# A d2 conv and mixture-of-experts kernel: router norm and residual sum read from PSUM, slot numbers cast by ScalarE

**Profiler page.** How to read it: one execution, slowest core, us unless ns; L and a number is a source line. 1 busy time by engine, 2 the same in 40 slices (tenths; PEclk the granted TensorE clock), 3 DMA queues, 4 the chain that set the end, 5 groups by cost and what they waited for, 6 DMA issues and landing times.

```text
span 1002.2 us, 10464 instructions
## 1 busy us (share of the span) xinstructions
PE 615.2 (61%) x3032; PEld 447.7 (45%) x3032; DVE 570.4 (57%) x1034; ACT 318.6 (32%) x520; POOL 466.8 (47%) x364
## 2 busy tenths in 40 slices
PE   1585868568667666554248888873776734555511
PEld 0354546446455444443136566552565633433300
DVE  3358597996775858685435656653656543323311
ACT  1425343304442615100035454552313202322300
POOL 0067789797858596898500000005667430000065
PEclk9878778658686767555569999996778856556555
DMA  6254353531645323420044554510000003343311
GB/s 254 57 132 99 94 127 84 160 103 41 156 117 126 109 71 88 99 63 0 15 163 147 172 168 144 167 49 17 14 18 19 13 9 96 90 108 85 81 34 35
DMA packets 79927, 90.75 MB, mean 91 GB/s; under 512 B 54782, under 2 KB 60158, under 8 KB 79870
## 3 DMA queue, kind: packets, MB, share of 16 engines
q1 hardware_dynamic: 75328, 84.68, 31.3%
q0 software_dynamic: 4096, 4.20, 1.8%
q10 hardware_dynamic: 446, 1.20, 0.3%
HBM read 37.67 MB, written 14.61 MB: 52 GB/s over the span
## 4 chain that ended last, share of the span: by engine, by line
issue 25%; PE 22%; POOL 21%; DVE 13%; SPq 8%; ACT 7%; DMA 4%; POOLq 0%; DVEq 0%; ACTq 0%
POOL sb_acc L1342 9%; POOL sb_yg L1373 5%; POOL xs L1354 4%; SPq L408 3%; PE ps_pa L476 2%; DVE sb_prod L1074 2%; PE ps_t L511 2%; PE ps_t L578 2%; PE ps_pb L596 2%; DVE sb_hats L1151 2%; PE ps_c L469 2%; ACT sb_hats L851 2%; PE ps_c L497 2%; POOL sb_rs L1381 1%; SPq L404 1%
## 5 line engine op out<-in xcount | busy, mean ns | idle before, releaser
L1342 POOL TENSOR_TENSOR sb_acc<-sb_acc,sb_prod 128x1024 f32<-128x1024 f32 x128 | 301.6, 2383 | 54.0 <-DVE sb_prod L1074 53.5
L1373 POOL DMA_INDIRECT sb_yg<-ys,sb_jdx x64 | 61.5, 960 | 325.1 <-DMA ys<-sb_yt 307.1
L1074 DVE TENSOR_TENSOR sb_prod<-ps_t,sb_hy 128x1024 f32<-128x1024 f32 x128 | 153.6, 1216 | 60.6 <-PE ps_t L511 37.6
L511 PE MATMUL ps_t<-sb_vbd,sb_hx 128*128 128x256 f32 x576 | 139.7, 389 | 76.1 <-DVE sb_prod L1074 68.4
L511 PEld LDWEIGHTS ps_t<-sb_vbd,sb_hx 128*128 128x128 f32 x576 | 109.5, 267 | 107.8 <-DVE sb_prod L1074 78.2
L1354 POOL DMA_INDIRECT xs<-sb_xr,sb_idx x64 | 63.9, 998 | 24.0 <-issue 15.4
L1204 DVE TENSOR_TENSOR sb_hid<-ps_t,sb_hid 114x512 f32<-114x512 f32 x69 | 46.5, 687 | 44.6 <-ACT sb_hid L872 40.9
L497 PE MATMUL ps_c<-sb_dwT,sb_omx 128*128 128x256 f32 x144 | 54.6, 537 | 22.5 <-DVE sb_hats L1060 18.9
L872 ACT ACTIVATE sb_hid<-ps_t 114x512 f32<-114x512 f32 x69 | 41.1, 598 | 46.1 <-PE ps_t L579 46.1
L497 PEld LDWEIGHTS ps_c<-sb_dwT,sb_omx 128*128 128x128 f32 x144 | 36.2, 268 | 32.0 <-issue 26.0
L476 PE MATMUL ps_pa<-sb_ypad,sb_diag 128*64 128x256 f32 x96 | 37.1, 566 | 9.9 <-ACT sb_yrep L778 9.9
(11 more groups left out here) (253 smaller groups left out, 1332.3 us busy)
## 6 DMA issues: line engine op xcount, KB each, us to landing
sb_hx<-sb_hats SPq DMA_DIRECT2D x384, 96.0 KB, 2.2
sb_acc<-in_wcat SPq DMA_DIRECT2D x16, 876.0 KB, 4.5
xs<-sb_x3t SPq DMA_DIRECT2D x16, 512.0 KB, 4.4
sb_yrep<-in_wcat SPq DMA_DIRECT2D x7, 876.0 KB, 4.5
sb_nt<-xs SPq DMA_DIRECT2D x64, 64.0 KB, 2.0
ys<-sb_yt SPq DMA_DIRECT2D x55, 64.0 KB, 2.0
sb_acc<-in_ucat SPq DMA_DIRECT2D x22, 160.0 KB, 2.3
sb_xt<-xs SPq DMA_DIRECT2D x46, 64.0 KB, 2.0
```

What stands on the lines that cost most here:

```text
L511: last = mm(tb[u % 2][:, j * 256:(j + 1) * 256], hx[q % 3][:, j, o:o + P], vbd[n % 2][:, j * 256:(j + 1) * 256], start=True, stop=True)
L1074: v.tensor_tensor(o.rearrange("p (g c q) -> p g c q", g=G, q=H), tb[u % 2][:, :].rearrange("p (g c q) -> p g c q", g=G, q=H), w, ALU.mult) ...
L1342: g.tensor_tensor(acc[n % 2][:, t, :], acc[n % 2][:, t, :], prod[a % 3][:, :], ALU.add).then_inc(s_pool_acc, 1)
L1373: g.indirect_dma_start(out=yg[b][:, t, z, :], out_offset=None, in_=ys[0:NJT[m] * TILE, :], in_offset=bass.IndirectOffsetOnAxis(ap=jdx[m][: ...
```

**Starting point.**

- time, median of 3 runs (lowest to highest): 1004.68 us (1004.22 to 1006.19)
- profiled execution: its time, its span: 1004.01 us, 1002.2 us
- PE busy, share of the span: 615.2 us, 61%
- VectorE (DVE) busy: 570.4 us, 57%
- GpSimd (POOL) busy: 466.8 us, 47%
- ScalarE (ACT) busy: 318.6 us, 32%
- conv stage, 100 to 160 us: PE, DVE, POOL, ACT busy: 45.53, 46.34, 47.33, 23.73 us of 60
- conv stage, 220 to 280 us: PE, DVE, POOL, ACT busy: 42.60, 42.68, 48.53, 23.05 us of 60
- TensorE clock granted, 100 to 400 us: 0.69 to 0.78 of full speed
- wait of POOL for DVE's products (the adds of line 1342), 60 to 460 us: 53.5 us in 23 waits
- wait of PE (line 511) for DVE's products, 60 to 460 us: 62.5 us in 55 waits

**Computes.**

```python
def _L0_conv_ref(x, ...):            # deformable 3x3 convolution, 8 groups, 9 taps
    y = jnp.einsum('nchw,oc->nohw', x, cv1_w) + cv1_b[None, :, None, None]
    ...
    d = _dcn_core(v, off, mask) @ op_w.T
    z = d @ cv2_w.T
    z = (z - bn_m) * (bn_g / jnp.sqrt(bn_v + EPS)) + bn_b
    z = z * jax.nn.sigmoid(z)
    return z.transpose(0, 3, 1, 2)

def _L0_ffn_ref(x, router_w, w1, w2, w3):       # 8 experts, hidden 682
    logits = flat @ router_w.T
    probs = jax.nn.softmax(logits, axis=-1)
    topk_probs, topk_idx = jax.lax.top_k(probs, TOP_K)
    ...                                          # silu(x w1) * (x w3), w2, gated sum

x = x + _L0_conv_ref(_ln_c(x), ...)
t = _to_tokens(x)
t = t + _L0_ffn_ref(_ln_t(t), ...)
x = _from_tokens(t, x)
x = x + _L1_conv_ref(_ln_c(x), ...)              # linear attention, 8 heads
t = _to_tokens(x)
t = t + _L1_ffn_ref(_ln_t(t), ...)               # 16 experts, hidden 128
x = _from_tokens(t, x)
```

**Modification.** Three things. `norm(n, 1)` and its statistics read the tokens of the residual sum from the PSUM tile `pb`, into which TensorE transposes them, and no longer from the SBUF copy `x1t` (ScalarE still makes that copy, and the statistics still wait for it). The activation of z is written back in place to `pb`, the tile `zT` is gone, and the residual sum on VectorE reads it from there. The cast of the slot numbers from f32 to u32 moves from VectorE to ScalarE as an activation with Copy, with a semaphore of its own, for both blocks' routing. The orders in `WEAVE` are changed too, on all five engines; the diff shows their first lines.

```diff
--- before.py
+++ after.py
@@ -37,34 +37,34 @@
...
     "sp": """
-        zzzzzzzzaa aaaapaaaaz zaapzzpaaa zzpaaazzpp ppaaaaaaxx xxxdxdxdxd xdxdxdxdxd xdxdxdxdxd xdxdxdxdxd xddddxxxxx xxxddddxxx
+        zzzzzzzzaa aaaapaaaaz zapazzpaaa zzpaaazzpp ppaaaaaaxx xxxdxdxdxd xdxdxdxdxd xdxdxdxdxd xdxdxdxdxd xddddxxxxx xxxddddxxx
...
     "act": """
-        aaaaaaaaaa aaaaaaaaaa papapaaaap paaaaapapa aapapppppa papaaaaaaa pppaaapapa aaaaaaaaap papaappaaa aaapapaapp papppppppp
-        ppxxuuxxuu xxduuduuxx uudxxuuduu xxuudxxuud uuxxuudxxu uduuxxuudx xuuduuxxuu dxxuuduuxx uudxxuuduu xxuudxxuud uuxxuudxxu
...
+        aaaaaaaaaa aaaaaaaaaa papapaaaap papaaaapap aaapapppaa papaaaaapp papaaapapa paaappapaa apapapaaap papaaapapa paaappappp
+        pppppppppp xxuuxxuuxx duuduuxxuu dxxuuduuxx uudxxuuduu xxuudxxuud uuxxuudxxu uduuxxuudx xuuduuxxuu dxxuuduuxx uudxxuuduu
...
     "dve": """
-        aaaaaaaaat taatattttt tttaaaatat atattttaat ttatptttpt apttaaapta tatapttpaa pttatttttp tttattaaap atatapttpt atpttptptt
...
+        aaaaaaaaat taatattttt tttataaata tatattttaa ttaptttpta pttaaaptat atapttpaap tttatttttp ttataaapta tatapttpta tpttptpttt
...
@@ -189,7 +189,6 @@
         acc = [sb(f"acc{b}", [P, TT, G * GC * H]) for b in range(2)]
         dsum = sb("dsum", [P, TT, C])
         dT = sb("dT", [C, PIX])
-        zT = sb("zT", [C, PIX])
         x1T = sb("x1T", [C, PIX])
 
 
@@ -319,7 +318,7 @@
             "s_dve_x2", "s_pe_xn2", "s_act_xn2", "s_pe_q", "s_pe_k", "s_pe_vv", "s_dve_km", "s_dve_qm", "s_dve_qs", "s_act_k",
             "s_act_v", "s_act_q", "s_pe_kt", "s_act_kt", "s_pe_c", "s_dve_c", "s_dve_qn", "s_pe_qt", "s_act_qt", "s_pe_mm",
             "s_dve_m", "s_pe_at", "s_dve_x3"))
-        s_dve_g, s_dve_rn, s_dve_rt = two("s_dve_g"), two("s_dve_rn"), two("s_dve_rt")
+        s_dve_g, s_dve_rn, s_act_ix, s_dve_rt = two("s_dve_g"), two("s_dve_rn"), two("s_act_ix"), two("s_dve_rt")
         s_gz = two("s_gz")
         s_dve_x4, s_pe_x4, s_act_o = map(sem, ("s_dve_x4", "s_pe_x4", "s_act_o"))
         s_out = two("s_out")
@@ -820,7 +819,7 @@
                 act.wait_ge(s_pe_z, n + 1)
                 if n == 0:
                     act.wait_ge(s_bn, 5)
-                af(zT[:, :], pb[0:C, 0:PIX], ACT.Silu, scale=bns[:, 2:3], bias=bns[:, 3:4]).then_inc(s_act_z, 1)
+                af(pb[0:C, 0:PIX], pb[0:C, 0:PIX], ACT.Silu, scale=bns[:, 2:3], bias=bns[:, 3:4]).then_inc(s_act_z, 1)
 
             def x1(n):
                 act.wait_ge(s_pe_x1t, n + 1)
@@ -837,6 +836,11 @@
                 act.wait_ge(s_pe_lg[m], n + 1)
                 af(lg[m][:, TT * n:TT * n + TT, :], bank_of(n, m)[:, 0:TT * NE[m]].rearrange("p (t e) -> p t e", t=TT),
                    ACT.Copy).then_inc(s_act_lg[m], 1)
+
+            def slots(n, m):
+                act.wait_ge(s_dve_rn[m], n + 1)
+                at = slice(TT * n, TT * n + TT)
+                af(idx[m][:, at, :], slot[m][:, at, :], ACT.Copy).then_inc(s_act_ix[m], 1)
 
             def gates(m):
                 act.wait_ge(s_dve_g[m], 2)
@@ -947,7 +951,7 @@
                 af(outT[n % 2][:, :], pab[n % 2][0:C, 0:PIX], ACT.Copy).then_inc(s_act_o, 1)
 
             steps = {"xn_channels": xn_channels, "cv1": cv1_bias, "values": values, "depthwise": depthwise, "row_distances": row_distances,
-                     "columns": columns, "sampled": sampled, "z": z_silu, "x1": x1, "xf": xf_copy, "logits": logits, "gates": gates,
+                     "columns": columns, "sampled": sampled, "z": z_silu, "x1": x1, "xf": xf_copy, "logits": logits, "slots": slots, "gates": gates,
                      "split": split, "nsplit": nsplit, "mx": mx_high, "up": silu, "mout": mout, "xn2_channels": xn2_copy,
                      "k_exp": k_exp, "v_copy": v_copy, "q_exp": q_exp, "k_tokens": k_tokens, "q_channels": q_channels, "nx": nx_high,
                      "nup": nsilu, "nout": nout, "x4": x4}
@@ -988,7 +992,7 @@
             def source(n, j):
                 if j == 0:
                     return tokens(pa)
-                return (x1t[:, TT * n:TT * n + TT, :], x2t[n % 2], x3t[:, TT * n:TT * n + TT, :])[j - 1]
+                return (tokens(pb), x2t[n % 2], x3t[:, TT * n:TT * n + TT, :])[j - 1]
 
             def stats(n, j):
                 if j == 0:
@@ -1086,7 +1090,7 @@
                 dve.wait_ge(s_act_z, n + 1)
                 if n:
                     dve.wait_ge(s_pe_x1t, n)
-                v.tensor_tensor(x1T[:, :], xT[n % 3][:, :], zT[:, :], ALU.add).then_inc(s_dve_x1, 1)
+                v.tensor_tensor(x1T[:, :], xT[n % 3][:, :], pb[0:C, 0:PIX], ALU.add).then_inc(s_dve_x1, 1)
 
             def bank_of(n, m):
                 return pb if m == 0 else pab[n % 2]
@@ -1120,8 +1124,6 @@
                 dve.wait_ge(s_pool_pk[m], n + 1)
                 at = slice(TT * n, TT * n + TT)
                 v.tensor_reduce(slot[m][:, at, :], pick[m][:, :, :, :], AX, ALU.add).then_inc(s_dve_rn[m], 1)
-                dve.wait_ge(s_dve_rn[m], 2 * n + 1)
-                v.tensor_copy(idx[m][:, at, :], slot[m][:, at, :]).then_inc(s_dve_rn[m], 1)
 
             def gate_tops(m):
                 dve.wait_ge(s_dve_top[m], 3 * B)
@@ -1164,7 +1166,7 @@
                     ins.then_inc(s_dve_rt[m], 1)
                     dve.wait_ge(s_dve_rt[m], done[0])
                 dve.wait_ge(s_dve_rk[m], 2 * B)
-                dve.wait_ge(s_dve_rn[m], 2 * B)
+                dve.wait_ge(s_dve_rn[m], B)
                 step(v.tensor_tensor(cnt[m][:, :], run[m][:, :], ebase[:, 0:e], ALU.subtract))
                 step(v.tensor_tensor(over[m][:, :, :], V(cnt[m][:, :], [[1, e], [0, 8]]), V(thr[:, :], [[0, e], [1, 8]]), ALU.is_gt))
                 step(v.tensor_reduce(ntile[m][:, :], over[m][:, :, :], AX, ALU.add))
@@ -1347,7 +1349,7 @@
                     if m:
                         for b in range(LB):
                             pool.wait_ge(s_ldx[b], 32 * loads(b))
-                pool.wait_ge(s_dve_rn[m], 2 * n + 2)
+                pool.wait_ge(s_act_ix[m], n + 1)
                 pool.wait_ge(s_dve_xn[1 + 2 * m], n + 1)
                 for t in range(TT):
                     for z in range(2):
@@ -1391,7 +1393,7 @@
                 e = NE[m]
                 pool.wait_ge(s_dve_rk[m], 2 * n + 1)
                 if n:
-                    pool.wait_ge(s_dve_rn[m], 2 * n - 1)
+                    pool.wait_ge(s_dve_rn[m], n)
                 g.tensor_tensor(pick[m][:, :, :, :], oh[m][:, TT * n:TT * n + TT, :, :], V(rank[m][:, :, :], [[e, TT], [0, 2], [1, e]]),
                                 ALU.mult).then_inc(s_pool_pk[m], 1)
 
```

More of the change, by code:

```diff
@@ L43 @@
     "pe": """
-        aaaaaaaaaa aaaaattttt atattaaata aaaattatta tttaattttt ttataptaaa paaaaaptta tttapttpta apttttatat ttaaataaaa aptaptttta
-        pttattptpt tpttttttpp ttapttapap ttaaataaaa aptatttata atttpptpat attaaapaaa aapttatpat taatttttaa taaataaaaa ttaptptapt
-        ptpaatttpt tttttaataa ataaaaatta ttpaptptat tptpttpttt tttttttttt ppttptttpp ttptttttpp ppppxxuudd uxuduudddx dududduxud
+        aaaaaaaaaa aaaaattttt atattaaata aaaattattt atttaatttt ttaaptaaap aaaaapttat ttapttptaa ptttttaatt taaataaaaa ptaptttapt
+        ttattptptt ptttatttta aptaaapaaa aapttattta pttptaaptt tttatattta aapaaaaapt attpttatpt paatttpttt tatatttaaa paaaaaptat
+        tpttatptpa atttptttta tatttaaapa aaaaptattp ttatptpatt tptttttttt ptpttpttpp ttptttttpp ppppxxuudd uxuduudddx dududduxud
         udduxddudu dduxududdu xddududdux ududduxddu dudduxudud duxddududd uxududduxd dududduxud udduxddudu dduxududdu xddududdux
@@ L51 @@
     "act": """
-        aaaaaaaaaa aaaaaaaaaa papapaaaap paaaaapapa aapapppppa papaaaaaaa pppaaapapa aaaaaaaaap papaappaaa aaapapaapp papppppppp
-        ppxxuuxxuu xxduuduuxx uudxxuuduu xxuudxxuud uuxxuudxxu uduuxxuudx xuuduuxxuu dxxuuduuxx uudxxuuduu xxuudxxuud uuxxuudxxu
-        uduuxxuudx xuuduuxxuu dxxuuxuduu dheeeeheoo oorroheeee rrheoooorr oheeeerrhe oooorrohee eerrheoooo rrorrxxuxx duxxduxxdu
-        xxduxxuxxu dddxxuxxdu xxuxxudddx xuxxduxxux xudddxxxud hhhhhhhh
+        aaaaaaaaaa aaaaaaaaaa papapaaaap papaaaapap aaapapppaa papapaaaap papaaapapa paaappapaa apapapaaap papaaapapa paaappappp
+        pppppppppp xxuuxxuuxx duuduuxxuu dxxuuduuxx uudxxuuduu xxuudxxuud uuxxuudxxu uduuxxuudx xuuduuxxuu dxxuuduuxx uudxxuuduu
+        xxuudxxuud uuxxuudxxu uduuxxuudx xuuxuduudh eeeeheoooo rrohreeeer rheroooorr ohreeeerrh eroooorroh reeeerrher oooorrorrr
+        rxxuxxduxx duxxduxxdu xxuxxudddx xuxxduxxux xudddxxuxx duxxuxxudd dxxxudhhhh hhhh
         """,
     "dve": """
-        aaaaaaaaat taatattttt tttaaaatat atattttaat ttatptttpt apttaaapta tatapttpaa pttatttttp tttattaaap atatapttpt atpttptptt
-        ttpttptapt aptttpttpp tataaatata tatpaatpat ptttpttapa aaptapatat ttaattattt tpattaaapt apaptatptt tptpttaatt attttttapa
-        aatapatapt tpttpttptp attttttttt ttpttptptt ptpttptptt tttphppppp pxxxuuxxuu xxduuuduxx uudxxuuudu xxuudxxuuu duxxuudxxu
```

(7 more changed lines are left out.)

**Effect.** Change in run time: -3.4%.

The changed kernel takes 971.62 us (968.29 to 972.2, 4 runs) against 1005.43 us for the kernel before in the same comparison: 33.8 us less, a ratio of 0.9657 with a 95% interval of 0.963 to 0.9683. The prediction was 988 us with 975 to 1001 as its range. The direction was right and the size was half.

A forecast was written before the change was run, and what follows sets the result against it. The prediction took GpSimd as the busiest engine of the conv stage, waiting 48 us for VectorE's products. Of 4.2 us freed per image, about 30 us over seven, it counted 17 us as real: 988 us, range 975 to 1001.

The forecast's parts named there:

- the sum: Conv stage: VectorE freed of 2 x 1.21 + 1.18 + 0.62 = 4.2 us per image, about 30 us over seven images.
- VectorE stalls on small instructions that work from SBUF to SBUF while GpSimd adds: Conv stage: such instructions wait for GpSimd's running add, PSUM readers do not; norm 1546 ns from SBUF, 335 from PSUM.
- A bit over half of the freed time is real, 17 us: Conv stage: of about 30 us freed on VectorE, 17 us shorten the kernel, as GpSimd works through queued products during stalls.
- The cast counted like the others, 1.18 us an image: Conv-stage routing: moving the cast to ScalarE frees VectorE of 1.18 us per image; it takes ScalarE some 0.2 us.
- The sum had the residual sum too cheap: Conv stage: residual sum takes 1103 ns, against 0.48 us without GpSimd adds, so 0.62 us is freed per image.
- The changed orders, taken as nothing in the sum and named only as the strongest way to a slower kernel (1012 us): Conv stage: taps delayed behind the previous image's work starve GpSimd and eat the gain, near 1012 us; chance of slower 0.10.
- That changed orders can cost this much: Conv stage, same slower case: delayed taps starve GpSimd longer and eat up the gain, time near 1012 us.
- The cap, that no more than the 48 us of GpSimd's wait for products can come back: Conv stage: GpSimd can't gain back more than the 48 us of 340 it sits idle for VectorE's products.

**Why the prediction was wrong in size.**

**The main cause of the 33.8 us is the new order of the steps, and it had no term in the sum.** (The order is the fixed sequence in which each engine works through the steps of the images.) With the operations of the kernel before and only the orders new, the kernel took 984.0 us, 21.4 us under before. Adding the new operations to the new orders gave the other 12.4 us (984.0 to 971.6). In the old orders the same operations gave 14.6 us (991.8 against 1006.3). So the two parts add up almost without touching one another. Nor did the orders work mainly by shortening VectorE's stalls: with norm and residual sum already reading PSUM, they gave 18.8 us (990.7 to 972.0 us, the cast on VectorE in both).

- *VectorE stalls on small instructions that work from SBUF to SBUF while GpSimd adds: right for the three that were moved.* Read from PSUM, the norm fell from 1546 to 334 ns an instruction and the residual sum from 1103 to 408 ns. It is not every SBUF-to-SBUF instruction: the reduce of the accumulator (`sb_dsum`) took 1210 ns in the kernel before, beside GpSimd's adds or with GpSimd idle. The Trainium skill, page "SBUF — State Buffer", section "Who interferes with whom", says that a cast or tensor_scalar in a two-port mode, or a VectorE instruction with two SBUF inputs, shares a port pair with GpSimd under an exclusive lock. The trace agrees: the 128x32 comparison of two SBUF tensors took 1038 ns on average and 192 ns with one input in PSUM, and the reduce has one input.
- *A bit over half of the freed time is real, 17 us: right in kind, a little large.* With the orders held new, norm, residual sum and cast fell from 14.3 + 8.4 + 8.5 = 31.2 us of VectorE's time over the eight images to 5.3 + 3.3 = 8.6, so 22.6 us were freed (the new orders had already shortened the norm's stalls, from 1427 to 893 ns an instruction) and 12.4 us came through, 0.55 of it. In the old orders the three took 42.6 us and 8.7 with the new operations: 33.9 us were freed, more than the 30 of the sum, and 14.6 came through, 0.43 of it. The sum had the residual sum too cheap: it took the mean of six images, 1103 ns, and the seventh was held for 4.25 us, which makes 1552 ns over the seven that have adds beside them.
- *The cast counted like the others, 1.18 us an image: wrong.* With the cast put back on VectorE the changed kernel took 972.0 us, against 971.6: its 9.0 us stood where VectorE was ahead, and their removal turned into 7.8 us of waiting. In the old orders, too, it made no difference (990.7 us with the cast on VectorE, 991.8 on ScalarE); with one image's cast placed six instructions later on ScalarE, GpSimd waited 8.53 us for it and the kernel took 998.5 us. In the new ones the norm gave 5.9 us (984.0 to 978.1) and the residual sum 6.1 (978.1 to 972.0).
- *The changed orders, taken as nothing in the sum and named only as the strongest way to a slower kernel (1012 us): the step that failed.* The diff showed different strings on all five engines, and I read them as a refit to the shorter steps. They move the preparation of images 4 to 7, which TensorE does in one block of some 10 us for each image. In the old order these blocks stood 13, 7, 1 and 0 taps behind the start of an image's 18, and in the new one 7, 6, 6 and 6. With the old operations and the old order from the preparation of image 6 on, nothing of the 21.4 us was left (1007.6 us); with the new order only there, 14.1 us were (992.2 us). At the start of an image VectorE has a reduce and a first tap that give GpSimd nothing to add, and a block beside them left GpSimd idle for 9.06 us at once. In the adds of images 4, 5 and 6 GpSimd was idle for 13.2, 15.8 and 13.0 us before and for 5.4, 6.3 and 4.3 after.
- *That changed orders can cost this much: right, though they went the other way.* With the preparation of four images moved two taps forward on every engine the changed kernel took 998.1 us instead of 971.6, and with that of two images moved four taps, 1004.9 us.
- *The cap, that no more than the 48 us of GpSimd's wait for products can come back: it held, and said little.* Between the first and the last add GpSimd was idle 81.9 us in all and is idle 48.4 us now.

What stays open: by what steps the place of the preparation costs as much as it does. A part is the cover by GpSimd's own work: with its scatters alone moved three adds away from the block, the changed kernel lost 6.0 us (977.7 against 971.6; 2.7 us by the ratios to the kernel before, 6.2 in the traces). It is not the whole. Moving the scatters into the gap of the kernel with early blocks gave back 1.9 us of 26 (996.2 against 998.1 us; 3.8 us in the traces), and moving one into the 9.06 us wait of the kernel before gave nothing (1006.0 against 1006.8 us). When the blocks were moved they also passed router steps, the preparation on the other engines moved with them, and these weren't tried apart. Moving the blocks of images 6 and 7 later in the old orders, with the rest untouched, wasn't tried either.

**What to carry to other kernels.**

Where every engine runs a fixed interleaving, an edit of the order is a change of its own: compare at which point of the repeating work each long block stands before and after, and give it a term and a sign in the sum. Split a pipelined stage into its periods (here every 16 adds of GpSimd) and compare the idle time in them, not their lengths: the lengths of 62, 55 and 57 us before held two, no and one scatter of 5 us, while the idle time was 13 to 16 us in each, against 4 to 6 in the changed kernel. Idle time that differs between periods of the same steps points to the order. Time freed on an engine counts only where that engine is behind: here, in the new orders the residual sum gave 6.1 us for the 5.5 it freed (8.8 to 3.3), the norm 5.9 for 8.9 (14.3 to 5.4), and the cast nothing for 9.0.

**What I had not expected of the hardware.**

- The stalls are not fixed costs of an instruction. The same norm took 1427 ns on average over the eight images in the old and 893 ns in the new orders, with nothing else changed. Where no add was running it took 0.31 us, and where one was, it ended with that add. Two such instructions in a row cost two adds (4.61 us), not one, and a single one was once held through two adds (the residual sum of image 6, 4.25 us).
- Part of a removed stall turns up in the next instruction of the kind: with the orders of before, the comparison of two SBUF tensors went from 724 to 1170 ns on average when norm and residual sum in front of it got faster. Taken from the changed kernel (8.3 us to 1.5, and the search for indices with it), it gave 4.7 us (966.9 against 971.6, with runs that overlap by a little).
- GpSimd waits as well, where VectorE is first. Its adds took 2383 ns on average before and 2374 ns after, so the sum is small, but single ones took 3.3 us instead of 2.36. In the kernel before, an instruction of VectorE with operands in SBUF alone starts 0.15 us ahead of an add, and the two adds behind it take 5.65 us, against 4.63 us for two adds back to back at 218 us:

```profile
242.27 1.27 DVE L1035 SCALAR_TENSOR_TENSOR sb_vbd<-sb_vh,sb_wide,sb_vm 128x1024 fp32r<-128x1024 f32 x1
...
242.42 5.65 POOL L1342 TENSOR_TENSOR sb_acc<-sb_acc,sb_prod 128x1024 f32<-128x1024 f32 x2 [1.23 <-DVE sb_prod L1074]
```
